# Channel mix: input statistics taken one batch further ahead, with two sets of buffers

## What was changed

VectorE's mix step s takes the statistics of batch s+4 instead of s+3, and GpSimd's computes rstd and shift of s+3 instead of s+2. ScalarE's still normalizes s+2. Even and odd batches have their own sets of statistics, rstd, shift and semaphores. VectorE and GpSimd each get one more mix step in `fill_mix`.

```diff
--- before.py
+++ after.py
@@ -583,7 +583,8 @@
     r = space.take([2, T, D])
     relu_k, k_act = space.take([N]), space.take([N])
     y = space.take([T, D])
-    ln_x, ln_y = Stats(L, "ln_x", with_shift=True), Stats(L, "ln_y")
+    ln_x = [Stats(L, "ln_x_even", with_shift=True), Stats(L, "ln_x_odd", with_shift=True)]
+    ln_y = Stats(L, "ln_y")
     now_ok, weights_ok = L.sem("now_ok"), L.sem("weights_ok")
     a_ok, aT_mm, aT_ok = L.sem("a_ok"), L.sem("aT_mm"), L.sem("aT_ok")
     k_mm, r_mm, r_ok, relu_ok, k_act_ok = (L.sem("k_mm"), L.sem("r_mm"), L.sem("r_ok"), L.sem("relu_ok"),
@@ -597,7 +598,7 @@
 
     def vector(dve):
         def step(s, u):
-            m, p = s + 3, s - 1
+            m, p = s + 4, s - 1
             if live(p):
                 dve.wait_ge(ln_y.rstd_done, p + 1)
                 upto(dve, x_ok, p)
@@ -612,8 +613,8 @@
                 take_moments(core, dve, ln_y, lambda t: y[:, t, :], s)
             if live(m):
                 dve.wait_ge(x_before, m + 1)
-                upto(dve, ln_x.shift_done, m)
-                take_moments(core, dve, ln_x, lambda t: x[:, m, t, :], m)
+                upto(dve, ln_x[m % 2].shift_done, m // 2)
+                take_moments(core, dve, ln_x[m % 2], lambda t: x[:, m, t, :], m // 2)
 
         return step
 
@@ -629,11 +630,11 @@
 
     def gpsimd(pool):
         def step(s, u):
-            h, p = s + 2, s - 1
-            if live(h):
-                upto(pool, a_ok, h)
-                take_rstd(core, pool, ln_x, h)
-                take_shift(core, pool, ln_x, h)
+            m, p = s + 3, s - 1
+            if live(m):
+                upto(pool, a_ok, m - 1)
+                take_rstd(core, pool, ln_x[m % 2], m // 2)
+                take_shift(core, pool, ln_x[m % 2], m // 2)
             if live(p):
                 pool.wait_ge(z_ok, p + 1)
                 pool.sem_inc(core.tick, 1)
@@ -651,9 +652,9 @@
                 upto(act, r_mm, f - 1)
                 nc.scalar.copy(aT[:, 1 - u, 1:1 + N], ps[:, bank_at(f), :]).then_inc(aT_ok, 1)
             if live(h):
-                act.wait_ge(ln_x.shift_done, h + 1)
+                act.wait_ge(ln_x[h % 2].shift_done, h // 2 + 1)
                 upto(act, aT_mm, h)
-                normalize_act(nc, ln_x, lambda t: a[:, t, :], lambda t: x[:, h, t, :]).then_inc(a_ok, 1)
+                normalize_act(nc, ln_x[h % 2], lambda t: a[:, t, :], lambda t: x[:, h, t, :]).then_inc(a_ok, 1)
             if live(f):
                 act.wait_ge(k_mm, f + 1)
                 upto(act, k_act_ok, f)
@@ -1034,6 +1035,7 @@
                 def fill_mix():
                     core.wait_weights(dve)
                     nc.vector.tensor_copy(future_bf[:, :], future[:, :]).then_inc(made, 1)
+                    mix_step(-4, 0)
                     mix_step(-3, 1)
                     mix.weights(dve)
                     mix_step(-2, 0)
@@ -1111,6 +1113,7 @@
                 mix_step = mix.gpsimd(pool)
 
                 def fill_mix():
+                    mix_step(-3, 1)
                     mix_step(-2, 0)
                     mix_step(-1, 1)
 
```

## The program it belongs to

```python
def _L0_ffn_ref(x, W_r, W_k, W_v, mu_r, mu_k):
    x_prev = jnp.concatenate([jnp.zeros((B, 1, C), x.dtype), x[:, :-1, :]], axis=1)
    xr = mu_r * x + (1.0 - mu_r) * x_prev
    xk = mu_k * x + (1.0 - mu_k) * x_prev
    r = jax.nn.sigmoid(jnp.einsum('btc,dc->btd', xr, W_r))
    k = jnp.einsum('btc,dc->btd', xk, W_k)
    k_act = jnp.square(jax.nn.relu(k))
    return r * jnp.einsum('btc,dc->btd', k_act, W_v)
...
x = x + _layernorm(_L0_ffn_ref(_layernorm(x, axis=-1), L0_ffn_W_r, L0_ffn_W_k, L0_ffn_W_v, L0_ffn_mu_r, L0_ffn_mu_k), axis=-1)
```

## The kernel as it stood

| what | value |
|---|---|
| time, median of 3 runs | 1410.52 us (1410.13 to 1412.04) |
| the profiled execution | 1408.64 us, span 1406.9 us |
| TensorE matmul busy | 1286.4 us, 91% of the span |
| VectorE busy | 1114.4 us, 79% |
| ScalarE busy | 833.1 us, 59% |
| GpSimd busy | 642.9 us, 46% |
| granted TensorE clock, mean | 0.969 of full |
| mix, statistics of one tile of 128 tokens (VectorE) | 275 ns, 4 per batch |
| mix, aggregation of one tile (VectorE) | 157 ns, 4 per batch |
| mix, normalization of one tile (ScalarE) | 485 ns, 4 per batch |
| mix, rstd of one batch (GpSimd) | 1011 ns |
| mix, residual add of one batch (GpSimd) | 1268 ns |

### Its profile

One profiled execution on the slowest core, in us unless ns is written; L12 is line 12 of the kernel. 1 busy time (PEld: TensorE's weight loads), 2 busy tenths in 40 slices (PEclk: granted clock), 3 DMA queues, 4 the chain that ended last, 5 costly groups with the idle time before them and its releaser, 6 DMA issues.

```text
span 1406.9 us, 30109 instructions
## 1 busy us (share of the span) xinstructions
PE 1286.4 (91%) x10596; PEld 781.8 (56%) x10596; DVE 1114.4 (79%) x3149; ACT 833.1 (59%) x1540; POOL 642.9 (46%) x954
## 2 busy tenths in 40 slices
PE   4989899876879999999999999986899999999997
PEld 2666666654544455454444545442566667667675
DVE  5899998765878999999999999863677777777763
ACT  3444444554448888888888888774345444454443
POOL 3444554555635666666666666443222223223211
PEclk9999999999879999999999999998899999999999
DMA  6000000003213333333333333200000000000000
GB/s 201 16 1 1 0 1 1 3 8 98 68 47 107 107 107 107 108 108 107 111 107 110 113 114 105 86 3 1 1 8 9 16 8 16 9 8 16 9 16 15
DMA packets 61303, 73.03 MB, mean 52 GB/s; under 512 B 5540, under 2 KB 50020, under 8 KB 61156
## 3 DMA queue, kind: packets, MB, share of 16 engines
q1 hardware_dynamic: 61156, 71.13, 17.3%
HBM read 32.77 MB, written 29.36 MB: 44 GB/s over the span
## 4 chain that ended last, share of the span: by engine, by line
PE 72%; DVE 11%; issue 5%; POOL 4%; ACT 3%; DMA 3%; SPq 1%; POOLq 0%; DVEq 0%; ACTq 0%
PE ps L1270 9%; PE ps L1216 6%; PE ps L526 5%; PE ps L1762 4%; PE ps L1810 4%; PE ps L1800 4%; PE ps L1698 4%; PE ps L1788 4%; PE ps L1230 3%; DVE att_stacks L266 3%; PE ps L1711 3%; DMA att_prep<-att_prep 3%; PE ps L503 2%; PE ps L1343 2%; PE ps L513 2%
## 5 line engine op out<-in xcount | busy, mean ns | idle before, releaser
L1130 ACT ACTIVATE att_e<-ps 128x512 f32<-128x512 f32 x640 | 349.1, 602 | 63.8 <-PE ps L1216 59.1
L1083 POOL TENSOR_SCALAR_AFFINE_SELECT att_e<-att_e 128x512 f32<-128x512 f32 (+1 forms) x320 | 174.8, 547 | 205.4 <-ACT att_e L1130 196.6
L1216 PE MATMUL ps<-att_stacks 50*128 50x384 bf16 (+3 forms) x1024 | 215.4, 305 | 14.6 <-ACT att_e L1130 10.6
L1230 PE MATMUL ps<-att_stacks 48*128 48x384 bf16 (+3 forms) x1024 | 209.2, 304 | 9.1 <-DVE att_top L947 3.9
L1270 PE MATMUL ps<-att_e,att_v 128*32 128x256 f32 (+2 forms) x2560 | 208.4, 398 | 7.4 <-POOL att_e L1083 5.8
L944 DVE TENSOR_REDUCE att_top<-ps 128x2 f32<-128x1024 f32 x128 | 155.1, 1215 | 25.5 <-PE ps L1250 23.8
L1216 PEld LDWEIGHTS ps<-att_stacks 50*128 50x128 bf16 x1024 | 70.0, 94 | 164.6 <-issue 71.4
L946 DVE TENSOR_REDUCE att_top<-ps 128x2 f32<-128x768 f32 x128 | 121.6, 950 | 13.0 <-PE ps L1250 11.4
L1472 DVE TENSOR_REDUCE moe_top<-ps 128x1 f32<-128x512 f32 x128 | 84.4, 681 | 13.2 <-PE ps L1691 13.0
L1250 PEld LDWEIGHTS ps<-att_future_bf 64*128 64x128 bf16 x1280 | 73.8, 96 | 23.4 <-issue 1.3
L1250 PE MATMUL ps<-att_future_bf 64*128 64x128 bf16 (+1 forms) x1280 | 83.0, 206 | 0.0
(11 more groups left out here) (197 smaller groups left out, 2922.8 us busy)
## 6 DMA issues: line engine op xcount, KB each, us to landing
att_stacks<-att_laid_out SPq DMA_DIRECT2D x128, 192.0 KB
att_laid_out<-att_prep SPq DMA_DIRECT2D x32, 384.0 KB, 2.9
att_prep<-att_prep SPq DMA_DIRECT2D x64, 128.0 KB, 2.4
att_laid_out<-att_prep SPq DMA_DIRECT2D x32, 256.0 KB, 3.0
x<-in_x SPq DMA_DIRECT2D x16, 256.0 KB, 3.0
att_laid_out<-att_prep SPq DMA_DIRECT2D x32, 128.0 KB, 2.9
out<-x SPq DMA_DIRECT2D x16, 256.0 KB, 2.3
att_stacks<-att_top_row SPq DMA_DIRECT2D x64, 8.0 KB
```

Source lines behind the costliest of these rows:

```text
L1083: nc.gpsimd.affine_select(blocks, blocks, pattern, ALU.is_ge, 0.0, 0, -1).then_inc(causal_ok, 1)
L1130: nc.scalar.activation(e[:, j, i * N:i * N + N], ps[:, BK_SCORE + i, :], ACT.Exp, scale=DH ** -0.5).then_inc(exp_ok, 1)
L1216: last = nc.tensor.matmul(ps[:, BK_SCORE + i, c:c + N - tile * P], k_stack[rows, u, pair, tile * P:tile * P + P], q_stack[rows, u, pair, t ...
L1230: nc.tensor.matmul(top_bank(n, i)[:, c:c + (qt + 1) * P], q_stack[rows, u, head // 2, qt * P:qt * P + P], k_stack[rows, u, head // 2, 0:(q ...
```

## Expected

A ring through the in-order queues was taken to bound the mix, no engine being full. About half of TensorE's 9.3 + 12.2 = 21.5 us of waits, some 9 us, was to be gained: 1402 us, 8 in 10 between 1393 and 1411.

## On the chip

New time over old: 0.9924, so faster.

The changed kernel took 1397.33 us in the median of 5 runs (1393.66 to 1399.1), the kernel before 1410.13 us in 5 (1405.6 to 1412.04): a ratio of 0.9924, 95% interval 0.9902 to 0.9946. The profiled execution took 1397.29 us with a span of 1395.5 us, 11.4 us less than the 1406.9 us of before. (Against 25 later runs of the kernel before, with a median of 1406.56 us, the gain is 9.2 us.)

What follows compares the result with a forecast made beforehand.

Steps and rivals of the forecast that it cites:

- a ring through the in-order lists: Channel mix from about 265 us: GpSimd's shift holds ScalarE's normalization, that TensorE's transposes; one buffer holds VectorE's statistics.
- two waits on the path: TensorE's transposes waiting for the normalization, 9.3 us, and its k projection for the copy of the transposes, 12.2 us.
- some 9 of the 21.5 us: Expected gain from TensorE's two waits; about half was expected to turn into other waits.
- The first term: TensorE's transposes waiting for ScalarE's normalization in the mix, 9.3 us, at most gained.
- the second: TensorE's k projection waiting for the copy of the transposes, 12.2 us, at most gained.
- GpSimd's attention work: With VectorE and the reordering transfers, expected to take about half of TensorE's 21.5 us as new waits.
- ScalarE's 27.0 us: ScalarE's normalization waiting in 8 waits for GpSimd's shift of the same step; should nearly vanish.
- The 7.0 us of VectorE: VectorE's statistics waiting for the one buffer; should nearly vanish with a second buffer.
- The 1.7 us of statistics: One batch of VectorE's statistics and aggregation, moving into the last attention-unit step, ahead of the mix.
- GpSimd's list keeps its order: In GpSimd's queue 1.6 us of rstd and shift still stands ahead of the residual add and second rstd.
- The feared loss by the clock: Waits only move and low clock lasts 40 us longer: 7 us more, 1417 us; slower by over 0.2%: chance 0.11.

## Afterwards

### Why the prediction was right

**The main cause.** In the kernel before, TensorE's transposes of the normalized input waited for ScalarE, and ScalarE for a shift that GpSimd made in the same step, in the costliest steps with work of the attention's preparation ahead of it in GpSimd's list. The change has GpSimd make the shift one step earlier. These waits of TensorE were 9.3 us in four places; in the changed kernel there are none, and the first attention score starts 9.99 us earlier, of a span that is 11.4 us shorter. With that one wait put back into the changed kernel, all buffers and distances kept, the waits are 11.0 us and the time is 1.0007 of the kernel before (0.9981 to 1.0033) instead of 0.9924.

**The path was named rightly.** The prediction followed a ring through the in-order lists: GpSimd's shift, ScalarE's normalization, TensorE's transposes. Three of the four waits fell in 311 to 337 us, where mix and attention preparation share the lists, at 2.68, 4.39 and 1.55 us. The start of the k projection gains 2.67 us by batch 8, 7.10 by batch 9 and 8.76 by batch 10, each step about its own wait. In the step of the 4.39 us two other terms nearly cancel (1.63 and 1.81 us): in the kernel before the 16 matmuls behind the 4.39 us of wait ran at a granted clock of 0.54 and took 3.58 us, in the changed kernel 1.95 us; and the next wait for the copy grew from 2.67 to 4.48 us.

**The size was about right, the split was not.** The prediction put two waits on the path, 9.3 us of the transposes and 12.2 us of the k projection for the copy ahead of it, and took some 9 of the 21.5 us. By the medians 12.8 us were gained (1410.13 to 1397.33), up to the first attention score 9.99 us. The first term was gained nearly whole (8.6 of 9.3 us are the three waits above); the second gained nothing, for its 12.2 us became 14.3 us. The copy stands behind other work in ScalarE's list, among it casts of the attention's preparation that wait for GpSimd (in the changed kernel one waited 3.07 us up to 323.16 us, and TensorE 4.48 us behind it), and the change doesn't touch those. The prediction had expected GpSimd's attention work to take part of the sum, but not which part. That a bit under half of the sum came out was thus luck: it was one term nearly whole and the other not at all.

**Most of ScalarE's 27.0 us was never on the path.** Before the change ScalarE waited 4.01, 2.56 and 4.28 us for the shift at 359, 370 and 381 us too, and TensorE had no wait for the normalization in those steps. There the transposes come later in TensorE's step, behind the r projection (L702), and the normalization was in time all the same.

**The 7.0 us of VectorE earned nothing by themselves.** With the second set of buffers alone they vanished and the time was 1.0012 of the kernel before (0.999 to 1.0035). Still the second set is needed: with the new distances and one set, GpSimd waited 29.9 us for ScalarE to free it, VectorE 14.1 us for GpSimd, and the time was 0.9994 (0.9972 to 1.0016). The 1.7 us of statistics that the change moves into the attention unit's last step cost nothing that shows: the first k projection starts at 261.13 us, before the change at 261.16 us.

**The statistics had to move too.** The prediction said that GpSimd's list keeps its order, with rstd and shift ahead of the residual add and the second rstd, and put no new cost on that. In the changed kernel that rstd waits 0.3 us in all for its statistics, but only because they went one batch further ahead with it. With rstd and shift moved and the statistics left, GpSimd waited 59.4 us for statistics of its own step, the residual add and the second rstd stood behind that wait, and the time was 1.0133 (1.0099 to 1.0167). In that run an add whose input was ready at 291.0 us ran at 296.37 us, behind a waiting rstd. The Trainium skill, Perfetto Trace Analysis, section Tensor Engine Instruction (MATMUL, LD_WEIGHTS), calls the execution queues of ACT, DVE and GPSIMD "strict FIFO"; the trace agrees with that order.

**The feared loss by the clock shows in one place, not in the sum.** The prediction's way to a slower kernel was a longer stretch at low clock. The mean granted clock was 0.969 before and 0.971 after. One wait of the transposes, 0.73 us up to 269.57 us before the change, fell away and gave the changed kernel 0.99 us by batch 5, and this was lost at once: after the same 3.49 us of idle TensorE the k projection's first two matmuls took 2.08 us instead of 1.12 us, and both kernels start the next transposes at 295.10 us.

**What stays open.** Behind the three waits the first score gains another 1.2 us (8.76 to 9.99). Of it 0.82 us arise between batches 13 and 14, where eight matmuls took 2.05 us at a granted clock of 0.50 before (at 376.52 us) and 1.22 us at 0.94 after; why the clock differs there stays open. And the span behind that score is 1.4 us shorter. In the six traces that last stretch varied between 1001.5 and 1006.4 us, the two outermost in kernels that differ from the changed one only in the mix, so the 1.4 us is within what it varies by and is put down to nothing.

### What to carry to other kernels

Of a table of waits count those of the engine that the end of the stage waits for, here TensorE: ScalarE's 27.0 us of waits were worth about what TensorE waited behind them, 9.3 us. When work is moved a step ahead in lists that run in order, give every link of its path the step, producer and buffer included; moved with one link left behind, the wait changed sides (1407.51 us with one set of buffers, no better than before) or grew in a list that carried other work behind it (1428.18 us with the statistics left where they were).

### What the runs showed of the hardware that was not expected

The granted clock can differ at the same place of nearly the same program. In 290 to 296 us, after 3.49 us of idle TensorE in both kernels, it was 0.80 of full before the change and 0.51 after, and the same two float32 matmuls of 512 columns took 1.12 and 2.08 us, the levels of 2.4 and 1.2 GHz. In the kernel before the clock fell about 1 us after the matmuls had begun (the next two took 1.83 us); in the changed kernel it was low before they began. With the one wait put back into the changed kernel the idle time there was 3.48 us, the clock stayed at 1.00 and the two matmuls took 1.13 us. A wait of several microseconds can so cost a second time right behind it, but need not, and a small gain ahead of one can vanish there.
